# Graph network kernel: constant products on TensorE in the attention loop, and 24 pairs of count scatters issued behind it

### What is the reference?

```python
# attention layer (heads of two convolutions, 16 in all as the kernel keeps them)
e = leaky_relu(alpha_s[src] + alpha_d[dst], 0.2)
m = segment_max(e, dst)
ex = exp(e - m[dst])
a = ex / (segment_sum(ex, dst)[dst] + 1e-16)
out = segment_sum(h[src] * a[:, :, None], dst)

# message passing layer; with the table of edge counts the sum over edges is a dense product
msg = norm[:, None] * (h[row] + edge_fea)
agg = segment_sum(msg, col)
```

### Which lines change?

`keep_clock` issues products of a constant identity with a constant mask, 240 columns, bf16, into a part of `p_out` that nothing reads: 3 at each of 8 places of a group. The wait for `added` moves to the head of the group, since these products write the same PSUM buffer. In rounds 0 to 23 the second pair of part 2 (`k == 2`) is not issued in the loop: VectorE copies its places and numbers to `place_late` and `number_late`, and GpSimd issues these 24 pairs later, 5 at the end of the loop's block, 15 beside the output product, 3 beside the normalisation, 1 beside the transposes. Loops over rounds are split in two (with and without late pairs), and the waits on `placed` count accordingly.

```diff
+LATE_ROUNDS, LATE_ATT, LATE_UNI, LATE_NORM = 24, 5, 20, 23
...
+        def scatter_late(pool, first, last):
+
+            for n in range(first, last):
+                pool.wait_ge(late_made, 2 * n + 2)
+                pool.wait_ge(placed, (CH - 2 * LATE_ROUNDS + 2 * n) * 16)
+                pool.nop().then_inc(waits_passed, 1)
+                for c in range(2):
+                    nc.gpsimd.indirect_dma_start(
+                        count_dram, bass.IndirectOffsetOnAxis(ap=place_late[:, n, c:c + 1].bitcast(U32), axis=0),
+                        number_late[:, 2 * n + c:2 * n + c + 1], None, compute_op=ALU.add).then_inc(placed, 16)
...
+        def issued(k, i, late):
+
+            return i * (BODY - 2) + (PRE + (0, 4, 6, 8)[k]) if late else i * BODY + (PRE + PARTS[k][0] - 2 * LATE_ROUNDS)
...
-                        def work(j, k, i):
+                        def work(j, k, i, late):
                             ahead = within(j, 3)
-                            r, before = (k + 3) % 4, i * BODY + PRE + PARTS[k][0]
+                            r, before = (k + 3) % 4, issued(k, i, late)
+                            second = k == 0 or (k == 2 and not late)
...
-                            if k % 2 == 0:
+                            if second:
                                 pair(k, 1, before + 2)
-                            else:
+                            elif k % 2 == 1:
                                 pair(k, 0, before)
...
-                        rounds(pool, work)
-                        pool.wait_ge(placed, CH * 16)
+                        rounds_in_two(pool, work)
+                        scatter_late(pool, 0, LATE_ATT)
                         pool.wait_ge(blank_out, 16)
...
+                        def keep_clock(k, n, fresh=False):
+
+                            for i in range(n):
+                                nc.tensor.matmul(p_out[k % 2][:, i % 2, 272:], ident_bf[:], mask[:, 1, 0:240], start=fresh, stop=True,
+                                                 skip_group_check=True)
+
                         def work(j, k, tiles):
+                            if not (isinstance(j, int) and j < 2):
+                                pe.wait_ge(added, j - 1)
+                            keep_clock(k, 3, True)
                             if within(j, 1):
                                 turn(j + 1)
+                                keep_clock(k, 3)
                                 turn_back(j + 1)
+                                keep_clock(k, 3)
                                 node_tops(j + 1, (k + 1) % 4)
-                            if not (isinstance(j, int) and j < 2):
-                                pe.wait_ge(added, j - 1)
                             for u in range(U - 1):
+                                keep_clock(k, 3)
                                 add_up(j, k, u)
                             if within(j, 1):
+                                keep_clock(k, 3)
                                 look_up(j + 1, tiles[k])
+                            keep_clock(k, 3)
                             add_up(j, k, U - 1)
...
-                        def at_place(k):
-                            n = PARTS[k][1] // 2
+                        def at_place(k, i, late):
+                            n = 1 if late and k == 2 else PARTS[k][1] // 2
                             TT(place[k][:, 0:n, :], place_f[:, 0:n, :], own_place[:].unsqueeze(1).broadcast_to([P, n, 2]),
                                ALU.add).then_inc(place_ready, 1)
+                            if late and k == 2:
+                                TT(place_late[:, bass.ds(i, 1), :], place_f[:, 1:2, :], own_place[:].unsqueeze(1), ALU.add).then_inc(late_made, 1)
+                                nc.vector.tensor_copy(number_late[:, bass.ds(i * 2, 2)], number[2][:, 2:4]).then_inc(late_made, 1)
...
+                    @block.gpsimd
+                    def _(pool):
+                        scatter_late(pool, LATE_ATT, LATE_UNI)
...
             def clear_tables(pool):
                 nc.gpsimd.memset(ewT[:], 0.0).then_inc(ew_zero, 1)
+                scatter_late(pool, LATE_UNI, LATE_NORM)
...
+                @block.gpsimd
+                def _(pool):
+                    scatter_late(pool, LATE_NORM, LATE_ROUNDS)
+                    pool.wait_ge(placed, CH * 16)
```

More of the change, by code:

```diff
@@ L196, in program @@
         tab = sb("tab", [P, NT, 2 * HW], F32)
+        place_late = sb("place_late", [P, LATE_ROUNDS, 2], I32)
+        number_late = sb("number_late", [P, 2 * LATE_ROUNDS], F16)
+        late_made = sem("late_made", True)
         early = top.enter_context(ExitStack())
@@ L837, in rounds, with rounds_in_two @@
                 work(GROUPS - 4 + k, k, GROUPS // 4 - 1)
+        def rounds_in_two(engine, work):
+            for k in range(4):
+                work(k, k, 0, True)
+            for first, last, late in ((1, LATE_ROUNDS, True), (LATE_ROUNDS, GROUPS // 4 - 1, False)):
+                with engine.Fori(first, last) as i:
+                    for k in range(4):
+                        work(i * 4 + k, k, i, late)
+            for k in range(4):
+                work(GROUPS - 4 + k, k, GROUPS // 4 - 1, False)
+        def issued(k, i, late):
+            return i * (BODY - 2) + (PRE + (0, 4, 6, 8)[k]) if late else i * BODY + (PRE + PARTS[k][0] - 2 * LATE_ROUNDS)
         def within(j, ahead):
@@ L1149, in new_top, with alike @@
                             TT(flat(tab[:, bass.ds(tile, 1), HW:]), best[:], best[:], ALU.max).then_inc(hi_ready, 1)
-                        def alike(g, k, i, n):
+                        def alike(g, k, i, n, late):
                             first, count = PARTS[k]
                             if n == 0 and not (isinstance(g, int) and g < 4):
-                                dve.wait_ge(placed, i * (BODY * 16) + (PRE + first + count - BODY) * 16)
+                                before = PRE + (-6, -4, -2, 0)[k]
+                                dve.wait_ge(placed, i * ((BODY - 2) * 16) + before * 16 if late else
+                                            i * (BODY * 16) + (before - 2 * LATE_ROUNDS) * 16)
                             one = STT(same[:, n, :], key_rep[k % 2][:, n // 2 * 2:n // 2 * 2 + 2, :].rearrange("p u e -> p (u e)"),
@@ L1197, in add_sums, with work @@
                             TT(own, own, p_out[q][:, :, 0:HALF], ALU.add).then_inc(added, 1)
-                        def work(j, k, i, tile_before, tile_after):
+                        def work(j, k, i, tile_before, tile_after, late=False):
                             o.enter(j)
@@ L1227, in work @@
                             n = o.did(no_edge(j + 1))
-                            alike(j + 1, k1, i1, 0)
+                            alike(j + 1, k1, i1, 0, late)
                             o.need(n)
                             n = o.did(node_max())
-                            alike(j + 1, k1, i1, 1)
+                            alike(j + 1, k1, i1, 1, late)
                             o.need(n)
@@ L1241, in work @@
                             if PARTS[k1][1] > 2:
-                                alike(j + 1, k1, i1, 2)
+                                alike(j + 1, k1, i1, 2, late)
                             o.need(n)
@@ L1248, in work @@
                             if PARTS[k1][1] > 2:
-                                alike(j + 1, k1, i1, 3)
+                                alike(j + 1, k1, i1, 3, late)
                             new_top(j + 1, tile_after)
@@ L1252, in work @@
                             o.need(n)
-                            at_place(k1)
+                            at_place(k1, i1, late)
                             assert o.n == PER
@@ L1267, in _ @@
                         for n in range(PARTS[0][1]):
-                            alike(0, 0, 0, n)
+                            alike(0, 0, 0, n, True)
                         o.link(if_first(0, 0, 0))
-                        at_place(0)
+                        at_place(0, 0, True)
                         o.begin(PER)
@@ L1274, in _ @@
                         for k in range(4):
[L1275 to L1279, removed]
+                            work(k, k, 0, tiles[k], tiles[k + 2], True)
+                        for first, last, late in ((1, LATE_ROUNDS, True), (LATE_ROUNDS, GROUPS // 4 - 1, False)):
+                            with dve.Fori(first, last) as i:
+                                tiles = read_registers(nc, group_table, i * 4 - 1, 6, ET.DVE, NT - 1)
+                                for k in range(4):
+                                    work(i * 4 + k, k, i, tiles[k], tiles[k + 2], late)
                         tiles = (*read_registers(nc, group_table, GROUPS - 5, 5, ET.DVE, NT - 1), None)
```

### Where does the old version spend its time?

How to read it: one execution, slowest core, us unless ns; L and a number is a source line. 1 busy time by engine, 2 the same in 40 slices (tenths; PEclk the granted TensorE clock), 3 DMA queues, 4 the chain that set the end, 5 groups by cost and what they waited for, 6 DMA issues and landing times. The chain is left out here.

```text
span 3975.3 us, 63564 instructions
## 1 busy us (share of the span) xinstructions
PE 3249.5 (82%) x15679; PEld 2205.7 (55%) x15680; DVE 2288.8 (58%) x7089; ACT 1316.1 (33%) x3037; POOL 2122.2 (53%) x1867
## 2 busy tenths in 40 slices
PE   7267877878878888856998989898969788988978
PEld 4145655555555565645555555555544566666644
DVE  8856676777767777768313131312252566766768
ACT  0123333333333333323413131313155545555522
POOL 0366788788888888850363636362000066766710
PEclk9977676777777767778899999999979999999999
DMA  6249656565556656642453535353239344444420
GB/s 257 51 130 295 139 132 140 137 138 142 138 132 140 139 135 141 141 75 41 140 179 111 181 114 180 110 186 107 87 92 271 95 126 123 128 120 124 125 54 22
DMA packets 471407, 528.87 MB, mean 133 GB/s; under 512 B 191947, under 2 KB 376489, under 8 KB 471223
## 3 DMA queue, kind: packets, MB, share of 16 engines
q0 software_dynamic: 141664, 236.21, 24.6%
q1 hardware_dynamic: 316938, 271.68, 23.5%
q10 hardware_dynamic: 12749, 20.33, 1.5%
HBM read 437.02 MB, written 70.53 MB: 128 GB/s over the span
## 5 line engine op out<-in xcount | busy, mean ns | idle before, releaser
L1065 PE MATMUL p_out<-rows,hot 128*128 128x266 f32 x2048 | 825.7, 558 | 41.5 <-DVE rows L1184 37.2
L990 POOL DMA_INDIRECT count_dram<-number,place x384 | 645.7, 1682 | 149.9 <-issue 116.7
L1065 PEld LDWEIGHTS p_out<-rows,hot 128*128 128x128 f32 x2048 | 519.0, 273 | 237.0 <-DVE rows L1184 131.9
L1605 POOL DMA_INDIRECT rec_dram<-records,edge_place x416 | 405.4, 975 | 438.3 <-PE p_hi L1638 225.0
L982 POOL DMA_INDIRECT rows<-att_dram,idx x512 | 543.2, 1061 | 162.7 <-issue 123.4
L1535 PE MATMUL p_hi<-cbuf,parts 128*128 128x400 f16 x1750 | 581.8, 332 | 0.0
L1534 PE MATMUL p_lo<-cbuf,parts 128*128 128x400 f16 x1750 | 581.8, 332 | 0.0
L2115 POOL DMA_INDIRECT col_rows<-col_dram,m_idx x440 | 416.5, 947 | 251.9 <-issue 129.4
L1562 DVE TENSOR_TENSOR node_sum<-p_hi,low_sb 128x400 f32<-128x400 f32 x80 | 45.9, 574 | 572.6 <-ACT low_sb L1553 572.6
L1184 DVE TENSOR_TENSOR rows<-rows 128x512 f32<-128x512 f32 x512 | 350.5, 685 | 0.2 <-ACT rows L951 0.2
L1048 PE MATMUL p_top<-rhs,hot 128*128 128x17 f32 x1024 | 174.8, 306 | 136.3 <-DVE rhs L1123 136.3
(11 more groups left out here) (394 smaller groups left out, 5955.8 us busy)
## 6 DMA issues: line engine op xcount, KB each, us to landing
cbuf<-count_dram SPq DMA_DIRECT2D x40, 2500.0 KB
dl_rep<-dl_dram SPq DMA_DIRECT2D x128, 256.0 KB
count_dram<-zeros SPq DMA_DIRECT2D x20, 1000.0 KB, 21.4
g_rows<-count_dram SPq DMA_DIRECT2D x25, 800.0 KB, 4.7
rec_dram<-blank ACTq DMA_DIRECT2D x1, 17600.0 KB, 72.1
m_group_rows<-rec_dram SPq DMA_DIRECT2D x110, 160.0 KB
records<-in_edges POOLq DMA_DIRECT2D x32, 520.0 KB
key_rep<-key_dram SPq DMA_DIRECT2D x64, 256.0 KB
```

The lines of the kernel that those rows point to most:

```text
L990: nc.gpsimd.indirect_dma_start(count_dram, bass.IndirectOffsetOnAxis(ap=place[r][:, n, c:c + 1].bitcast(U32), axis=0), number[r][:, 2 * n ...
L1065: m = nc.tensor.matmul(p_out[q][:, side, 0:HALF], hot[k][:, u, :], rows[k][:, u, side * HALF:(side + 1) * HALF], start=(u == 0), stop=(u = ...
L1605: nc.gpsimd.indirect_dma_start(rec_dram, bass.IndirectOffsetOnAxis(ap=edge_place[:, at:at + 1].bitcast(U32), axis=0), records[b % 3][:, j, ...
```

### What were the times without the change?

| | |
|---|---|
| median of 3 runs | 3980.3 us |
| profiled execution, its own time | 3976.98 us |
| its span in the profile | 3975.3 us |
| busy PE / PEld / DVE / ACT / POOL | 82% / 55% / 58% / 33% / 53% |
| attention loop, first to last p_out product | 284.7 to 1760.3 us |
| granted PE clock over the span | 0.862 |

### Faster or slower?

The edit hardly moved the run time (+0.16%).

The changed kernel took 3988.57 us (median of 27 runs, 3977.46 to 3993.61) against 3981.11 us of the kernel before (27 runs): the ratio is 1.0016, 95% interval 1.001 to 1.0021. It is slightly slower, by about 6 us.

What follows compares the result with a forecast made beforehand. The prediction took GpSimd to bound the attention loop. 75 us gained there less 33 us lost behind it made 42 us, so 3938 us, between 3890 and 3990, with chances 0.80 faster, 0.06 within 0.2%, 0.14 slower.

Steps and rivals of the forecast that it cites:

- forecast sum: Whole kernel: 75 us gained in the attention loop less 33 us lost behind it, 42 us faster.
- GpSimd sets the pace of the loop: Attention loop: GpSimd has nothing left over and takes about 11.5 us a group; the DVE and PE chain takes less.
- Two scatters fewer give 4.0 us a round, of which about 75 us in all are kept: Attention loop, 24 rounds: GpSimd loses 4.0 us a round, 95 us in all; 75 us counted as gained.
- Most of the products fall into waits: PE in the attention loop: 24 products add 2.6 us a group, making 9.4 of 10.5 us, mostly in waits.
- The chain of 10.1 us a group: DVE and PE in the attention loop: zz to new maximum at full clock, plus about 1 us for the next lookup.
- The clock rises: PE in the attention loop: busy 9.4 of 10.5 us, about the share at which the later stage is granted 0.98.
- Five pairs lengthen the loop's block by 25 us, three the normalisation by 8: Behind the loop: five put-off pairs add about 25 us; three need 17 us where 12 are there, with its end about 8.
- Fifteen pairs, 87 us, fit beside the next stage: Stage after the loop, 1781 to 1873 us: fifteen put-off pairs at 5.8 us each fit there.
- the clock stays near 0.74 and the kernel takes 4020 us: Attention loop: products cost 3.5 us a group in the chain, loop gains nothing or loses 20 us; chance of slower 0.14.

### Why was the prediction wrong?

The forecast was 3938 us, 42 us faster; the kernel is about 6 us slower (3988.57 against 3981.11 us, ratio 1.0016). The main cause of the outcome is what the put-off scatters cost behind the loop: the loop ends 44.5 us earlier, and three waits at the ends of the blocks behind it grow by 53.7 us. With the 24 pairs never issued the same kernel takes 3932.4 us, a ratio of 0.9871, and its waits there are about those of the kernel before. Against the forecast sum, 75 us gained less 33 us lost, both terms were off: the loop gave 30.5 us less and the tail took 20.7 us more.

- **"GpSimd sets the pace of the loop": right.** With the constant products alone the clock in the loop rose from 0.75 to 0.95 and the rounds stayed at 45.9 us; GpSimd issued 429 instructions in 700 us with and without them.
- **"Two scatters fewer give 4.0 us a round, of which about 75 us in all are kept": the term that was mis-sized.** The loop gave 44.5 us, with rounds (four groups each) of 44.4 us instead of 45.9. The prediction had the chain of groups, which runs from one lookup over VectorE's maximum to the next lookup, at 10.1 us a group, below the 10.5 us that GpSimd would need, so that it would not stand in the way. In the changed kernel it did: with a second pair left out of each round as well the rounds stayed at 44.3 to 44.4 us.
- **"Most of the products fall into waits": wrong where it mattered, and this is why the chain was that long.** Six of the 24 stand between the lookup and the transpose `p_in`, for which VectorE's scan waits. Each takes 0.1 us, and the wait is 1.30 us with them and 0.76 us without. With these six left out the rounds were 42.5 us and the kernel took 3948.4 us (ratio 0.9915); with the six moved to where PE waits for VectorE (behind `turn_back`), still 24 a group, the rounds were 42.0 us, GpSimd was full again, and it took 3944.4 us (0.9911). Its loop ended 89.0 us earlier than that of the kernel before (1673.38 against 1762.36 us), so the 75 us were there to be had. It is the place and not the number that cost, as far as rounds in which GpSimd is full can show. The prediction checked the sum of PE's time (9.4 of 10.5 us) and not what each product stands in front of.
- **The chain of 10.1 us a group itself is not measured alone.** It was summed over one group at full clock. In the kernel before, the same group takes 11.6 us from its `zz`, VectorE's first instruction behind a lookup, to the next one (starts 1110.93 and 1122.52 us), and VectorE idles 1.99 us ahead of the second for no reason that the profile shows; but there GpSimd sets the pace. The best rounds, with GpSimd full, show only that four groups of the chain fit into 42.0 us.
- **"The clock rises": right, and worth little here.** With the pairs put off but no products the loop, at a clock of 0.79, had rounds of 43.2 us, and ended 24 us earlier than with them at 0.96; that kernel took 3974.4 us (ratio 0.9974). In the kernel before, TensorE's slow stretches had been hidden behind GpSimd, as the unchanged rounds with the products alone show.
- **"Five pairs lengthen the loop's block by 25 us, three the normalisation by 8": right,** 28.4 and 8.2 us by the growth of the waits.
- **"Fifteen pairs, 87 us, fit beside the next stage" (the block of the output product): wrong, 17.0 us.** The sum took 5.8 us for each, read ahead of the loop. The first of them shares the DMA engines with the block's own loads and stores, which keep these engines fully busy for 14 us, and the next pair waited 19.57 us for it instead of 2.25. So the fifteen took 106.4 us (1765.56 to 1871.96 us), and the stage is 92.6 us long without them.
- **The rival "the clock stays near 0.74 and the kernel takes 4020 us"** had the direction. Its reason was wrong, since the clock rose to 0.96; its second part, products that stand in the chain, was right for six of the 24.

Each half of the change alone was slightly faster than the kernel before: 3973.6 us with the products alone (0.9972) and 3974.4 us with the pairs alone (0.9974). Together they are slower: the products left the rounds as they were while GpSimd set the pace, and the loop ended 24 us later with them where it did not. Why the products alone gave 11 us at unchanged rounds is open, and the move of the wait for `added`, which goes with the products in all these kernels, was not run alone.

### What carries over to other kernels?

When work is taken off the engine that sets a loop's pace, the gain ends at the next chain; measure that one from a point of one iteration to the same point of the next, over several, and not as a sum of its parts. Filler products belong where PE waits for a result that is not yet there, never between a product and one that another engine waits for. Put-off serial work has a price at every block end that waits for it; compare its length, with the traffic that it will meet, to the room that is there.

### What did the runs show of the hardware?

- In the loop the granted clock went from 0.75 (PE busy 561 of 700 us) to 0.96 (596 of 700) with the products, and to 1.00 with 24 products moved out of the chain (616 of 700 us busy). With 18 products it was 0.96 as well.
- A scatter pair for which the next one otherwise waits about 2.25 us was waited for 19.57 us while plain transfers kept the DMA engines busy (share 1.00 from 1772 to 1786 us). 144 of the pair's 288 packets moved only from 1786 us on, 18.6 us after the second scatter started. The same wait was 19.11 us with the pairs alone and 17.07 us with the six products moved.
- GpSimd stood idle for about 18 us after its last scatter of the loop, in every kernel in which a pair followed: 17.80 us in the changed kernel, 18.68 us with the pairs alone, 18.30 us with the six products moved. In the changed kernel no DMA packet moved in it from 1716.5 us on. In the kernel before, the other engines wait 18.26 us at this place, and no packet moved from 1762 to 1780 us, so the scatters had landed by then. No run here shows the cause, and it was not looked for.

```profile
1731.71 1.55 POOL L343 DMA_INDIRECT count_dram<-number_late,place_late  x1 [17.80 <-issue]
```
